# Perceiver layer: GpSimd's total of the softmax denominators is added to the DMA total by a transfer, and the sums move to step 40

## The diff under test

For heads 0 to 14, GpSimd issues one more accumulating transfer, from `pool_sum` to `dma_sum`, after the addition of quad 2 of the next head; it first waits for its own additions of the old head and for all the old head's transfers. TensorE sums `dma_sum` alone, at step 40 instead of 21 (44 in the last head), behind the burst of that step. The last head gets bursts of its own, and its quads 10 and 12 go to GpSimd and DMA in place of TensorE. The store of the denominators is put behind the second quarter of the next head's key loads.

```diff
-DEN_AT = 21
+DEN_AT = 40
+TOTAL_AT = 2
+LAST_BURSTS = {13: (0, 1), 21: (2, 3), 29: (4, 5), 37: (6, 7), 45: (8, 9), 53: (10, 11), 61: (12, 13)}
+LAST_TAIL_AT, LAST_DEN_AT = 5, 44
...
-LAST_OWNER = "DBBDBBDBPDPPPPPP"
+LAST_OWNER = "DBBDBBDBPDBPDPPP"
...
-    return 16 * ((len(quads_of(OWNER, "D")) - 1) * (h // 2) + sum(k <= q for k in quads_of(owners(h), "D")) - 1)
+    return 16 * (len(quads_of(OWNER, "D")) * (h // 2) + sum(k <= q for k in quads_of(owners(h), "D")) - 1)
...
+        STORE_AT = 2
...
+                    if h and c == STORE_AT:
+                        store_den(h - 1)
...
-                store_den(h)
+            store_den(H - 1)
...
             def denominators(h):
                 bank = den_bank(h)
-                pe.wait_ge(dma_added[h % 2], dma_adds(h))
+                pe.wait_ge(dma_added[h % 2], dma_adds(h) + (16 if h < H - 1 else 0))
                 if h < H - 2:
                     pe.wait_ge(part_done, PARTS * (h + 2) + DEN_UNIT + 1)
                 for j in range(4):
-                    pe.matmul(bank[j * HD:(j + 1) * HD, :], ones[:, 0:HD], dma_sum[:, h % 2, j * S:(j + 1) * S],
-                              start=h < H - 1, stop=False)
+                    m = pe.matmul(bank[j * HD:(j + 1) * HD, :], ones[:, 0:HD], dma_sum[:, h % 2, j * S:(j + 1) * S],
+                                  start=h < H - 1, stop=h < H - 1)
+                if h < H - 1:
+                    m.then_inc(den_done, 1)
+                    return
                 pe.wait_ge(pool_added, pool_adds(h))
...
+                    if h == H - 1 and k in LAST_BURSTS:
+                        values(h, LAST_BURSTS[k])
...
+            def fold_total(h):
+
+                pool.wait_ge(pool_added, pool_adds(h))
+                pool.wait_ge(dma_added[h % 2], dma_adds(h))
+                pool.dma_start(dma_sum[:, h % 2, :], pool_sum[:, h % 2, :], accum_op=ALU.add).then_inc(dma_added[h % 2], 16)
+
             for h in range(H):
                 for q in range(QUADS):
                     if owners(h)[q] == "D":
                         fold(h, q)
                     if owners(h)[q] == "B":
                         add(h, q)
+                    if q == TOTAL_AT and h:
+                        fold_total(h - 1)
```

More of the change, by code:

```diff
@@ L569, in score_bank, with tail_at, den_at @@
             return score[(KT * h + k) % BANKS]
+        def tail_at(h):
+            return LAST_TAIL_AT if h == H - 1 else TAIL_AT
+        def den_at(h):
+            return LAST_DEN_AT if h == H - 1 else DEN_AT
         def den_bank(h):
             return pass1[UNIT_BANKS - 1] if h >= H - 2 else pass1[DEN_UNIT % UNIT_BANKS]
+        STORE_AT = 2
         DEN_UNIT = DEN_AT + AHEAD - 2
@@ L736, in _ @@
                         unit(to, n)
-                    if k == TAIL_AT and h:
+                    if k == tail_at(h) and h:
                         values(h - 1, TAIL)
-                    if k in BURSTS:
+                    if h < H - 1 and k in BURSTS:
                         values(h, BURSTS[k])
-                    if k == DEN_AT and h:
+                    if k == den_at(h) and h:
                         denominators(h - 1)
+                    if h == H - 1 and k in LAST_BURSTS:
+                        values(h, LAST_BURSTS[k])
             values(H - 1, TAIL)
@@ L834, in _ @@
                 for k in range(KT):
-                    if k == TAIL_AT + 1 and h:
+                    if k == tail_at(h) + 1 and h:
                         values_out(h - 1)
                     exponential(h, k)
-                    if k == DEN_AT and h:
+                    if k == den_at(h) and h:
                         denominators_out(h - 1)
```

## What the kernel has to compute

```python
x = x + _L0_xattn_ref(_layernorm(x), ctx, ctx, Wq, bq, Wk, bk, Wv, bv, Wo, bo)
...
def _L0_xattn_ref(query, key, value, ...):
    q = query @ Wq + bq;  k = key @ Wk + bk;  v = value @ Wv + bv     # 512 / 8192 / 8192 rows
    ...                                                               # 16 heads of 32 columns
    scores = jnp.einsum('bhqd,bhkd->bhqk', q, k) / jnp.sqrt(HEAD_DIM)
    attn = jax.nn.softmax(scores, axis=-1)                            # over 8192 keys
    out = jnp.einsum('bhqk,bhkd->bhqd', attn, v)
    ...
    return out @ Wo + bo
x = x + linear_attention(_layernorm(x), ...)
x = x + top_2_of_8_experts(_layernorm(x), ...)
```

## The kernel as it stood

| quantity | value |
|---|---|
| median of 3 runs | 1437.45 us |
| the profiled execution, its own time | 1432.64 us |
| its span | 1430.9 us |
| TensorE (PE) busy | 1372.7 us, 96% |
| VectorE (DVE) busy | 866.8 us, 61% |
| ScalarE (ACT) busy | 705.2 us, 49% |
| GpSimd (POOL) busy | 800.6 us, 56% |
| DMA over 400 to 1150 us, share of 16 engines | software queue (the accumulating transfers) 54.1%, hardware queue 32.5% |
| accumulating transfers in it | 75 of 1024 KB, median 9.3 us from issue to landing |
| first sums of a head by TensorE | 466.0 us; those of head 14 at 1152.02 us |

### Its profile

How to read it: one execution, slowest core, us unless ns; L and a number is a source line. 1 busy time by engine, 2 the same in 40 slices (tenths; PEclk the granted TensorE clock), 3 DMA queues, 4 the chain that set the end, 5 groups by cost and what they waited for, 6 DMA issues and landing times. The chain is left out here.

```text
span 1430.9 us, 19478 instructions
## 1 busy us (share of the span) xinstructions
PE 1372.7 (96%) x7238; PEld 907.1 (63%) x7238; DVE 866.8 (61%) x1358; ACT 705.2 (49%) x1280; POOL 800.6 (56%) x267
## 2 busy tenths in 40 slices
PE   9999999999999989999999999999999986989999
PEld 7678888888755555555555565555555532777777
DVE  5333434343478777878777787788777503456552
ACT  4222313122256666766666676676666764431310
POOL 4000000000049989999989999999999964411441
PEclk9999999999999999999999999999999998999999
DMA  8386575757558889998889898999998554310110
GB/s 275 106 251 203 185 226 166 245 170 216 169 133 197 188 194 194 198 215 189 197 179 215 187 202 194 205 194 206 201 198 194 123 118 152 98 50 1 54 65 30
DMA packets 110562, 242.59 MB, mean 170 GB/s; under 512 B 18001, under 2 KB 51025, under 8 KB 95122
## 3 DMA queue, kind: packets, MB, share of 16 engines
q1 hardware_dynamic: 99250, 159.74, 38.0%
q0 software_dynamic: 11232, 81.79, 29.5%
HBM read 99.39 MB, written 53.61 MB: 107 GB/s over the span
## 5 line engine op out<-in xcount | busy, mean ns | idle before, releaser
L787 POOL TENSOR_TENSOR pool_sum<-prob,pool_sum 128x2048 f32<-128x2048 f32 x139 | 655.6, 4716 | 428.9 <-PE out_ps L701 400.6
L752 DVE TENSOR_REDUCE parts<-pass 128x1 f32<-128x512 f32 x952 | 580.5, 680 | 148.5 <-PE pass L673 147.0
L823 ACT ACTIVATE prob<-score 128x512 f32<-128x512 f32 x868 | 443.1, 620 | 159.0 <-PE score L688 158.9
L688 PE MATMUL score<-qs,keys 97*128 97x512 f32 x993 | 404.7, 411 | 2.6 <-PEq L85 2.4
L673 PE MATMUL pass<-keys,qs 96*128 96x512 f32 x952 | 380.0, 399 | 0.0
L688 PEld LDWEIGHTS score<-qs,keys 97*128 97x128 f32 x993 | 187.7, 189 | 148.7 <-issue 90.7
L701 PE MATMUL out_ps<-prob,vh 128*32 128x512 f32 x1792 | 212.2, 597 | 3.7 <-ACT prob L823 3.7
L673 PEld LDWEIGHTS pass<-keys,qs 96*128 96x128 f32 x952 | 181.5, 191 | 37.1 <-issue 7.1
L245 ACT ACTIVATE khi<-proj,bk_sb 128x512 fp32r<-128x512 f32 x64 | 43.8, 690 | 216.6 <-PE proj L395 214.2
L310 DVE SCALAR_TENSOR_TENSOR klo<-proj,bk_sb,khi 128x512 fp32r<-128x512 f32 x64 | 47.8, 750 | 117.5 <-ACT khi L245 117.5
L701 PEld LDWEIGHTS out_ps<-prob,vh 128*32 128x32 f32 x1792 | 48.4, 109 | 110.5 <-issue 80.5
(11 more groups left out here) (218 smaller groups left out, 1374.3 us busy)
## 6 DMA issues: line engine op xcount, KB each, us to landing
dma_sum<-prob POOLq DMA_DIRECT2D x78, 1024.0 KB, 9.2
keys<-keys_high SPq DMA_DIRECT2D x112, 256.0 KB, 7.3
keys_high<-khi SPq DMA_DIRECT2D x16, 1024.0 KB, 4.4
keys_low<-klo SPq DMA_DIRECT2D x16, 1024.0 KB, 7.8
values<-o_part SPq DMA_DIRECT2D x16, 1024.0 KB, 8.8
vh<-values SPq DMA_DIRECT2D x32, 512.0 KB, 7.2
o_part<-in_ctxT SPq DMA_DIRECT2D x15, 1024.0 KB, 10.8
keys<-keys_low SPq DMA_DIRECT2D x56, 256.0 KB, 5.8
```

The costliest lines, as they stand in the source:

```text
L688: pe.matmul(score_bank(h, k)[:, :], keys[0:KM, u, k * P:(k + 1) * P], qs[0:KM, h % 3, :], start=True, stop=True).then_inc(score_ready, 1)
L752: dve.tensor_reduce(parts[:, n % C, n // C:n // C + 1], pass1[n % UNIT_BANKS][:, :], AX.X, ALU.max).then_inc(part_done, 1)
L787: pool.tensor_tensor(total, four(h, q), total, ALU.add).then_inc(pool_added, 1)
L823: act.activation(one(h, k), score_bank(h, k)[:, :], ACT.Exp, scale=1.0 / math.sqrt(HD)).then_inc(exp_done, 1)
```

## Expected

The prediction took GpSimd to fall behind TensorE and become the limit. It summed 1437 us before, plus 13 for falling behind, plus 20 for the collision, less 5, to near 1465 us, range 1430 to 1500 us.

## On the chip

The edit cost 6.3% of the run time.

The changed kernel takes 1527.84 us, the median of 4 runs (1522.95 to 1531.3), against 1436.91 us before, the median of 4 runs: 1.0634 times as long, with a 95% interval of 1.0612 to 1.0657, or 91 us more. The profiled execution has a span of 1523.4 us.

The account below looks back on a forecast made before the run.

Parts of the forecast that it names:

- GpSimd's falling behind: At GpSimd's heads: 49.7 to 50.4 us against 49.1 makes it the limit, 8 to 18 us in 14 heads, 13 summed.
- took 5 off: At the last head and by the lag allowed once: about 5 us less in the sum.
- the transfer's collision with that of quad 3: Both go out within a microsecond; quad 3 landing 1 to 3 us late for quad 6 adds 14 to 42 us.
- GpSimd's standing still: Before issuing the total, GpSimd waits some 3.7 us a head for the old head's last transfer; 3 to 3.7 counted.
- The saving on TensorE: Sums and waiting removed in 15 heads: some 30 us, 2 us a head; fewer last-head quads give another 2 us.
- The wait for the last transfer: At TensorE's sums: 16.9 us of waiting that should mostly go at step 40.
- second sums: TensorE no longer sums GpSimd's total in 15 heads: 16.7 us of 16 sums, about 1 us a head.
- the other outcome: Last transfer lands early, quad ring absorbs GpSimd's lag, TensorE's saving counts: near 1412 us; chance of faster 0.19.

## Looking back

### Why the prediction was wrong

The forecast was 1465 us, in a range of 1430 to 1500, and slower with a chance of 0.75. The kernel is slower, but by 91 us and not by 28. Below, a quad is four tiles of exponentials, 1 MB, and a head has 16 of them. Quads 3, 6, 9, 12 and 15 are added by transfers that GpSimd issues, each when the one before it has landed.

**The main cause of the 91 us is GpSimd's new transfer of its total, right behind quad 2.** GpSimd works its instructions in order and had about 3 us to spare in a head. Now it stands still until the old head's last transfer has landed, and the total then delays the next transfer. With the transfer and its waits both taken out, and the rest of the change kept, the kernel took 1420.0 us; with the waits alone 1460.8 us; with the transfer too 1527.8 us. A head takes 47.5, 50.2 and 54.9 us in these three, and 49.0 us in the kernel before. The prediction added 13 us for GpSimd's falling behind, took 5 off and added 20 for the transfer's collision with that of quad 3, 28 us in all. Measured against the kernel before, the change with the waits alone is 24 us slower (not 8), and the transfer costs another 67 (not 20). These 67 include its issue, 0.6 us a head or some 9 us, which the prediction had in its 13.

**The step that failed is the size of the collision.** The step was: "If quad 3 lands 1 to 3 us too late for quad 6, that is another 14 to 42 us", with 20 us in the sum. Issued 0.6 us behind the total (once 1.2), quad 3 landed after 12.9 to 15.5 us, against a median of 9.3, and quad 6 wanted it about 10 us after issue. The changed kernel stood 45.0 us in 12 waits for a transfer ahead, most of them quad 6's for quad 3, up to 5.5 us each. With the row of maxima, which TensorE needs for a head's first score, loaded early from a constant, GpSimd's transfers waited only 1.7 us for ScalarE and quad 6 waited for quad 3 in each of 15 heads, 2.9 to 6.6 us, together 69 us. The transfer with its effects cost 67 us, and with a quarter of its bytes 55 of these were gone. The numbers at hand said that there was little room: addition, addition and issue leave about 10.2 us between transfers that land after 9.3, a margin of one microsecond. That a second megabyte in front would use up several more was an estimate open to the prediction, and it wasn't made.

**GpSimd's standing still was right in mechanism and underpriced.** The step said 3 to 3.7 us a head, and a head of 49.7 to 50.4 us by it. The trace after has 38.5 us in 14 heads, 2.75 us each, and the kernel with the waits alone has heads of 50.2 us (51.1 without the last, short one). But 41 us lie between it and the kernel without the waits, and 24 between it and the kernel before, where the terms for it were 13 less 5.

**The saving on TensorE was partly seen.** The wait for the last transfer went as forecast: with nothing added on GpSimd 5.7 of its 16.9 us were left, and that kernel, which still sums both totals, gained 16 us over the one before. Its heads took 48.2 us (47.5 with the last, short one); less the second sums of 1 us that is near the 47 us that the prediction gave as TensorE's need. No run shows the saving of the second sums by itself. The time named for the other outcome, 1412 us, is 25 us below the kernel before, while the savings counted are some 32 us; the difference isn't accounted for.

**The clock was left out.** In the kernel after TensorE idled 4.13 us up to 701.00 us and then ran at the lower of its two clocks. Two stretches of its timeline, and the windows (columns PE, PEld, DVE, ACT and POOL busy, then clock, DMA share and GB/s):

```profile
701.00 1.94 PE L737 MATMUL pass<-dma_sum,ones 128*32 128x512 f32 x8 [4.13 <-DMA dma_sum<-pool_sum]
...
705.17 0.63 PE L687 MATMUL pass<-keys,qs 96*128 96x512 f32 x1
705.59 0.63 PE L702 MATMUL score<-qs,keys 97*128 97x512 f32 x1
...
707.94 0.39 PE L687 MATMUL pass<-keys,qs 96*128 96x512 f32 x1
708.17 0.40 PE L702 MATMUL score<-qs,keys 97*128 97x512 f32 x1
```

```profile
701.00:703.00 2.00, 2.00 (x9) 0.34 (x9) 0.00 (x0) 0.00 (x0) 0.90 (x1) 0.50 1.01 250
703.00:707.00 4.00, 4.00 (x10) 3.14 (x11) 2.39 (x4) 2.47 (x5) 0.00 (x0) 0.50 0.72 177
707.00:711.00 4.00, 4.00 (x26) 1.75 (x24) 3.46 (x6) 2.96 (x6) 3.62 (x2) 0.98 0.59 109
```

The granted clock is 0.50, that is 1.2 GHz, for 6 us, and then near 2.4 GHz; matmuls of 512 columns start 0.42 us apart at the low clock and 0.23 us apart at the high one. Not every wait did this: in the kernel before, TensorE idled up to 3.7 us at its sums, and its granted clock stayed at 1.00 there. The Trainium skill (TensorE: Matmul & The Clock Gate, What's actually happening) says that the gate has only these two settings and that the default is the slow one; the trace agrees on the two settings, with 0.50 and, for the window in which the clock rises, a mean of 0.98. The low clock is the likely reason that TensorE's busy time rose by 31 us although it has fewer matmuls: the mean granted clock fell from 0.987 to 0.949, and a score matmul took 428 ns on average in place of 411. Whether it adds to GpSimd's pace in the changed kernel isn't shown. With TensorE's waits for the row removed the time stayed at 1527.95 us, but in that kernel TensorE idled at its sums instead, and its mean clock was 0.944.

**A tempting cause is only a symptom.** In the changed kernel TensorE waits longest, 42.1 us, for the row of maxima, four transfers of half a kilobyte. Their landing took at most 2.9 us before and up to 9.1 us after. The Trainium skill (DMA: Bandwidth & Descriptors, Issuing engines are not separate DMA queues) says that transfers of all issuing engines interleave on the same 16 DMA engines; this agrees with the longer landing, though no run here shows which transfer stood in the row's way. With the row loaded early from a constant the wait vanished, and TensorE waited for the total instead. Where GpSimd holds the pace, the row's waits are time that TensorE has to lose anyway.

**What stays open.** Between the changed kernel and the one without the transfer and its waits lie 108 us, and issuing and summing the total later takes away about half of them. With the total behind quad 4 GpSimd waited 10.2 us for transfers in place of 83.5, and the kernel took 1489.4 us; with the sums at step 52 instead of 40 as well it took 1471.7 us. This is still 52 us above the kernel without the transfer, and GpSimd's transfers now wait 44 us for ScalarE and 18 us for transfers ahead. TensorE waits 37.0 us in 13 heads for the row, whose transfers land after 5.1 us (median; at most 7.4), against 2.3 us before. There the late row may be a cause and not a symptom; the row wasn't loaded early in that kernel, so this isn't shown.

### What to carry to other kernels

An engine that works in order and is busy 46 of 49 us has little room for a wait in its stream, even if its work is off the critical path. Before adding a transfer to a chain in which each waits for the last, compare the chain's spacing with the landing time (10.2 and 9.3 us here): at such a margin one more transfer ahead of it costs several microseconds in each round, here 67 us in 15 heads, or 4.5 us in each. And before curing the longest wait on the busiest engine, ask who sets the pace: here 42 us of waiting went away, and the time stayed the same.

### What the runs showed of the hardware

- Accumulating transfers of 1 MB within SBUF, issued in pairs 0.6 us apart, landed after 7.0 to 10.1 us (the first of the pair) and 12.9 to 15.5 us (the second). With 256 KB in front instead (median landing 3.4 us), the second landed after 7.9 to 12.5 us, and the waits behind it fell from 45.0 to 9.9 us.
- The DMA share was 0.90 before and 0.91 after, at 197 and 195 GB/s, over 454 to 954 us: the share didn't tell the kernel with an additional megabyte a head from the one without. The head became longer instead. It wasn't the most that the DMA engines moved: with the total issued two quads later and read later, the same stretch has 0.94 and 207 GB/s.
- Four transfers of 0.5 KB, issued from another queue, landed after 1.9 to 2.9 us before and 1.9 to 9.1 us after, with one more accumulating transfer in each head.
